# Squares of Y's state on ScalarE, Y's attention terms in a second bank, and new orders behind the GRU

## The diff under test

ScalarE squares three of the four tiles of Y's state instead of none (of X's it still squares two), and the first half of Y's sum at the very end. X's and Y's attention terms get banks of their own; Y's is one that Y's aggregation writes later, which therefore waits for Y's maxima. The four `keep_warm` matmuls between X's first and third aggregation are gone. On VectorE the fourth maximum of X comes straight behind Y's state variance, two of X's reciprocals move behind other work, and the orders of attention and L3 are changed on TensorE, ScalarE, VectorE and GpSimd. The arithmetic stays.

```diff
-        back_banks, es_bank = (x_agg, y_agg), b_hn
+        back_banks, es_banks = (x_agg, y_agg), (b_hn, b_xn)
...
+                        elif kind == "att" and s == Y and t == 0:
+
+                            pe.wait_ge(umax_ready[Y], NT)
...
 
                     pe.wait_ge(r_ready, STEPS)
-                else:
-
-                    pe.wait_ge(umax_ready[X], NT)
+
                 for t in range(NT):
-                    last = nc.tensor.transpose(es_bank[:, cols(t)], ecol[s][:, 0, t:t + 1].to_broadcast([P, P]),
+                    last = nc.tensor.transpose(es_banks[s][:, cols(t)], ecol[s][:, 0, t:t + 1].to_broadcast([P, P]),
...
                 if s == Y and h == 1:
 
-                    pe.wait_ge(umax_ready[Y], NT)
+                    pe.wait_ge(umax_ready[X], NT)
...
             keep_warm(2, X)
             att_agg(X, (0,))
-            keep_warm(3, Y)
             att_bcast(Y)
+            att_agg(X, (1,))
             att_lin_start(Y, 0)
-            att_agg(X, (1,))
-            keep_warm(1, Y)
-            att_agg(X, (2, 3))
+            att_agg(X, (2,))
+            att_agg(X, (3,))
             att_lin_start(Y, 1)
             att_lin(X, 0)
             att_agg(Y, (0,))
+            att_agg(Y, (1,))
+            att_agg(Y, (2,))
             att_lin(X, 1)
-            att_agg(Y, (1, 2, 3))
+            att_agg(Y, (3,))
             l3_agg(X, (0,))
             att_lin(Y, 0)
             att_lin(Y, 1)
             l3_agg(X, (1, 2, 3))
+            l3_lin(X, 0)
             l3_agg(Y, (0,))
-            l3_lin(X, 0)
+            l3_lin(X, 1)
             l3_agg(Y, (1,))
-            l3_lin(X, 1)
             l3_agg(Y, (2, 3))
             l3_lin(Y, 0)
             l3_lin(Y, 1)
...
-            def state_squares(s, h):
-
-                act.wait_ge(res_ready, HT)
-                for t in half(h):
+            def state_squares(s):
+
+                for t in range(act_squares[s]):
+                    act.wait_ge(res_ready[s], t + 1)
                     last = nc.scalar.activation(xo[s][:, t, :], y[s][:, t, :], ACT.Square, accum_out=ssq[s][:, t:t + 1])
-                last.then_inc(state_squared, 1)
+                last.then_inc(squared[s], 1)
...
+            def last_squares(s, h):
+
+                act.wait_ge(y_summed, 1)
+                for t in half(h):
+                    last = nc.scalar.activation(xo[s][:, t, :], y[s][:, t, :], ACT.Square, accum_out=ssq[s][:, t:t + 1])
+                last.then_inc(squared[s], 1)
...
-            step(STEPS - 1, after_hb=[lambda: state_squares(X, 0)], n_first=True)
+            step(STEPS - 1, after_hb=[lambda: state_squares(X)], n_first=True)
             att_logits(X, 0)
             att_logits(X, 1)
             att_exp(X, 0)
             att_exp(X, 1)
+            state_squares(Y)
             att_logits(X, 2)
...
             att_norm(X, 0)
             agg_copy("att", Y, 0)
+            agg_copy("att", Y, 1)
             att_norm(X, 1)
-            agg_copy("att", Y, 1)
             att_squares(Y, 1)
             agg_copy("l3", X, 0)
+            att_norm(Y, 1)
             agg_copy("l3", X, 1)
-            att_norm(Y, 1)
+            l3_norm(X, 0)
             agg_copy("l3", Y, 0)
-            l3_norm(X, 0)
             agg_copy("l3", Y, 1)
+            last_squares(Y, 0)
             l3_norm(X, 1)
             l3_norm(Y, 0)
...
-                    if s == X and h == 0:
-                        r.then_inc(res_ready, 1)
+                    if t < act_squares[s]:
+                        r.then_inc(res_ready[s], 1)
...
-                if s == X:
-                    dve.wait_ge(state_squared, 1)
+                dve.wait_ge(squared[s], 1)
...
-                    out=att[s][:, t, :], in0=att[s][:, t, :], in1=es_bank[:], scale=1.0, scalar=-3e38,
+                    out=att[s][:, t, :], in0=att[s][:, t, :], in1=es_banks[s][:], scale=1.0, scalar=-3e38,
...
             att_max(X, 2)
-            post(Y, between=[lambda: att_inverse(X, 0)])
+            att_inverse(X, 0)
+            y_marks = post_res(Y, 0)
+            y_marks = y_marks + post_res(Y, 1)
+            y_squared = state_squares(Y, y_marks)
+            state_variance(Y, y_squared)
             att_max(X, 3)
+            state_times_wa(Y)
             sum_times_wa(Y)
             att_minus_max(X, 1)
+            attention_terms(Y)
             att_inverse(X, 1)
-            attention_terms(Y)
             att_minus_leaky(X, 1)
             att_max(Y, 0)
             att_inverse(X, 2)
             att_max(Y, 1)
+            att_minus_max(Y, 0)
             att_inverse(X, 3)
-            att_minus_max(Y, 0)
             att_minus_leaky(Y, 0)
             att_max(Y, 2)
             att_max(Y, 3)
@@ -1270,25 +1292,24 @@
             att_minus_leaky(Y, 1)
             att_agg_copy(X, 1)
             att_inverse(Y, 1)
+            att_inverse(Y, 2)
             att_moments(X, 0)
-            att_inverse(Y, 2)
             att_inverse(Y, 3)
             att_moments(X, 1)
+            l3_biased(X, 0)
             att_moments(Y, 0)
+            att_variance(Y, 1)
+            att_norm(Y, 0)
             l3_biased(X, 1)
-            att_norm(Y, 0)
-            att_variance(Y, 1)
             l3_biased(Y, 0)
-            l3_biased(X, 0)
+            l3_biased(Y, 1)
             l3_sum(X, 0)
             l3_squares(X, 0)
-            l3_biased(Y, 1)
             l3_variance(X, 0)
             l3_sum(X, 1)
             l3_squares(X, 1)
             l3_variance(X, 1)
             l3_sum(Y, 0)
-            l3_squares(Y, 0)
             l3_sum(Y, 1)
             l3_variance(Y, 0)
...
             att_weight(X, 0)
             inverse_state_std(Y)
+            att_weight(X, 1)
             norm_state(Y, 0)
-            att_weight(X, 1)
             norm_state(Y, 1)
```

More of the change, by code:

```diff
@@ L178, in gnn_kernel @@
         ecol_ready, umax_ready, nmx_ready = event("ecol_ready"), event("umax_ready"), event("nmx_ready")
-        res_ready, state_squared, att_squared = sem("res_ready"), sem("state_squared"), sem("att_squared")
+        res_ready, squared = event("res_ready"), event("squared")
+        act_squares = (HT, 3)
+        y_summed = sem("y_summed")
         bias3c_ready, weights_centred = sem("bias3c_ready"), sem("weights_centred")
@@ L676, in att_squares @@
                                                 accum_out=ssq[s][:, t:t + 1])
-                last.then_inc(att_squared, 1)
+                last.then_inc(squared[s], 1)
             def att_norm(s, h):
@@ L1070, in state_variance, with post @@
                 dve.wait_ge(dve_done, last)
-                if s == X:
-                    dve.wait_ge(state_squared, 1)
+                dve.wait_ge(squared[s], 1)
                 nc.vector.tensor_scalar(ve[s][:], ssq[s][:], 1.0 / C, LN_EPS, ALU.mult, ALU.add)\
                     .then_inc(var_ready["gru"][s], 1)
[L1076 to L1080, removed]
+            def post(s):
+                last = state_squares(s, post_res(s, 0) + post_res(s, 1))
                 state_times_wa(s)
@@ L1147, in att_variance @@
                 ts = slice(h * HT, (h + 1) * HT)
-                dve.wait_ge(att_squared, 1)
+                dve.wait_ge(squared[s], 2)
                 nc.vector.scalar_tensor_tensor(ve[s][:, ts], ssq[s][:, ts], C * LN_EPS, deg3_c[s][:, ts],
@@ L1180, in l3_sum @@
                 ts = slice(h * HT, (h + 1) * HT)
-                sum_mark[s][h] = tick(nc.vector.tensor_tensor(
-                    y[s][:, ts, :], tiles(lin_banks["l3"][s][h][:])[:, ts, :], x3b[s][:, ts, :], ALU.add))
+                added = nc.vector.tensor_tensor(
+                    y[s][:, ts, :], tiles(lin_banks["l3"][s][h][:])[:, ts, :], x3b[s][:, ts, :], ALU.add)
+                if s == Y and h == 0:
+                    added.then_inc(y_summed, 1)
+                else:
+                    sum_mark[s][h] = tick(added)
             def l3_squares(s, h):
@@ L1190, in l3_variance @@
             def l3_variance(s, h):
-                dve.wait_ge(dve_done, squares_mark[s][h])
+                if s == Y and h == 0:
+                    dve.wait_ge(squared[s], 3)
+                else:
+                    dve.wait_ge(dve_done, squares_mark[s][h])
                 ts = slice(h * HT, (h + 1) * HT)
```

## The program it belongs to

```python
# per graph: x (512 x 128), adj (512 x 512)
x = layernorm(x + relu((norm(adj) @ x) @ kernel))
h = x
for i in range(4):                                   # the GRU
    m = einsum('bjn,bjd->bnd', adj, h @ weight[i])
    h = gru_cell(m, h, w_ih[i], w_hh[i], b_ih[i], b_hh[i])
x = layernorm(x + h * nodemask)                      # the "state"
h = x @ W_pre                                        # attention
logits = leaky_relu((h @ a_snd)[:, :, None] + (h @ a_rec)[:, None, :], 0.2)
att = softmax(where(adj > 0, logits, -1e9), axis=1)  # then masked to 0
x = layernorm(x + att @ h)
z = (D^-1/2 adj D^-1/2 @ x) @ weight + bias          # L3, D = row sums
out = layernorm(x + z)
```

## Where the time went without the edit

| | |
|---|---|
| time, median of 3 runs | 121.64 us (120.79 to 122.87) |
| the profiled execution | 121.84 us; span of the slowest core 120.1 us (cores 118.3 to 120.1) |
| busy, share of the span | TensorE 91%, VectorE 76%, ScalarE 61%, GpSimd 29% |
| chain that ended last | TensorE 72%, VectorE 14%, DMA 3%, GpSimd 3%, ScalarE 2%, issue 2% |
| granted TensorE clock | mean 0.985 to 0.996 by core; core 0: 1.00 in every stretch from 84 to 113.6 us |

### Profiler output for the unedited kernel

How to read it: one execution, slowest core, us unless ns; L and a number is a source line. 1 busy time by engine, 2 the same in 40 slices (tenths; PEclk the granted TensorE clock), 3 DMA queues, 4 the chain that set the end, 5 groups by cost and what they waited for, 6 DMA issues and landing times.

```text
span 120.1 us, 1825 instructions; the slowest of 8 cores (118.3 to 120.1 us)
## 1 busy us (share of the span) xinstructions
PE 109.7 (91%) x534; PEld 88.7 (74%) x534; DVE 91.0 (76%) x318; ACT 73.1 (61%) x160; POOL 35.3 (29%) x58
## 2 busy tenths in 40 slices
PE   5799999999999999999999999999895899999900
PEld 4589987767886778788878888788673588899800
DVE  0145699799898986977989979889899697367660
ACT  4373957836855575774766846774487499633620
POOL 3042287028104004321043310400521554522440
PEclk9999999999999999999999999999999999999998
DMA  2999986000000000000000000000000000000022
GB/s 88 238 264 274 330 310 88 15 0 3 0 0 0 5 0 0 0 0 0 0 0 3 0 5 0 0 0 0 0 0 0 0 8 3 0 0 0 2 86 90
DMA packets 4042, 5.44 MB, mean 45 GB/s; under 512 B 960, under 2 KB 2368, under 8 KB 4032
## 3 DMA queue, kind: packets, MB, share of 16 engines
q1 hardware_dynamic: 4032, 5.33, 15.6%
HBM read 4.80 MB, written 0.52 MB: 44 GB/s over the span
## 4 chain that ended last, share of the span: by engine, by line
PE 72%; DVE 14%; DMA 3%; POOL 3%; ACT 2%; issue 2%; POOLq 1%; DVEq 0%
PE b_u L383 4%; PE b_u L381 4%; PE b_u L382 4%; DMA a_raw_x<-in_adj 3%; PE b_t L375 3%; PE b_r L310 3%; PE b_xn L310 3%; PE b_u L391 3%; PE b_lin L474 3%; PE b_r L381 3%; PE b_r L383 3%; PE b_lin L310 3%; PE b_agg L310 3%; PE b_r L382 3%; PE b_z L381 2%; PE b_z L382 2%
## 5 line engine op out<-in xcount | busy, mean ns | idle before, releaser
L1384 POOL TENSOR_TENSOR hT_lo_y<-hT_y,hT_hi_y 128x512 fp32r<-128x512 f32 x3 | 3.9, 1291 | 19.3 <-ACT hT_hi_y L641 19.3
L724 ACT ACTIVATE ng<-rg,bih 128x512 f32<-128x512 f32 x8 | 5.8, 724 | 5.0 <-DVE rg L1017 4.9
L713 ACT ACTIVATE rg<-b_r,half_b 128x512 f32<-128x512 f32 x8 | 5.5, 690 | 5.0 <-PE b_r L383 4.9
L719 ACT ACTIVATE zg<-b_z,half_b 128x512 f32<-128x512 f32 x8 | 5.5, 689 | 4.3 <-PE b_z L383 4.3
L474 PE MATMUL b_lin<-ones,ident 128*128 128x256 f32 x16 | 6.7, 568 | 1.4 <-POOL exps L1306 1.4
L1384 POOL TENSOR_TENSOR hT_lo_x<-hT_x,hT_hi_x 128x512 fp32r<-128x512 f32 x3 | 3.9, 1289 | 14.1 <-ACT hT_hi_x L641 14.1
L1344 POOL TENSOR_TENSOR rstd_y<-ve_y,exps 128x2 f32<-128x2 f32 x6 | 4.5, 752 | 11.3 <-DVE ve_y L951 6.3
L698 ACT ACTIVATE uT_hi<-b_u 128x512 fp32r<-128x512 f32 x8 | 4.8, 600 | 4.7 <-PE b_u L383 2.7
L1012 DVE SCALAR_TENSOR_TENSOR rg<-rg,hb 128x512 f32<-128x512 f32 x8 | 5.5, 688 | 1.5 <-ACT rg L713 1.5
L381 PE MATMUL b_u<-a_hi_y,hn_hi_y 128*128 128x512 f32 x16 | 6.6, 410 | 0.0
L383 PE MATMUL b_u<-a_hi_y,hn_lo_y 128*128 128x512 f32 x16 | 6.3, 392 | 0.0
(11 more groups left out here) (367 smaller groups left out, 368.2 us busy)
## 6 DMA issues: line engine op xcount, KB each, us to landing
a_raw_x<-in_adj SPq DMA_DIRECT2D x4, 256.0 KB, 4.5
a_raw_y<-in_adj SPq DMA_DIRECT2D x4, 256.0 KB, 7.4
wiht<-in_wiht SPq DMA_DIRECT2D x1, 576.0 KB, 9.1
whht<-in_whht SPq DMA_DIRECT2D x1, 576.0 KB, 9.8
x_x<-in_x SPq DMA_DIRECT2D x1, 256.0 KB, 6.3
x_y<-in_x SPq DMA_DIRECT2D x1, 256.0 KB, 7.8
w1t<-in_w1t SPq DMA_DIRECT2D x1, 256.0 KB, 7.9
out<-xo_x SPq DMA_DIRECT2D x2, 128.0 KB, 1.7
```

The lines of the kernel that those rows point to most:

```text
L713: nc.scalar.activation(rg[:], b_r[:], ACT.Tanh, bias=half_b[:, layer, 0:1], scale=0.25)\
L719: nc.scalar.activation(zg[:], b_z[:], ACT.Tanh, bias=half_b[:, layer, 1:2], scale=0.25)\
L724: nc.scalar.activation(ng[:], rg[:], ACT.Tanh, bias=bih[:, layer, 2:3], scale=0.5)\
L1384: nc.gpsimd.tensor_tensor(hT_lo[s][:], hT[s][:], hT_hi[s][:].bitcast(F32), ALU.subtract)\
```

## Forecast, written ahead of the run

Bound: up to 96.10 us a VectorE and GpSimd chain through Y's state, deviation and attention terms, then TensorE without a gap until 113.5. Sum: 121.6 less 0.6 (end 0 to 0.1) is 121.0 us, range 120.1 to 121.9.

## Timing with the edit

The kernel now needs 0.69% less time.

| | before | changed |
|---|---|---|
| time, median of 20 runs each | 121.69 us (120.79 to 123.10) | 120.91 us (119.74 to 122.47) |
| ratio of the times | | 0.9931, 95% interval 0.9903 to 0.9959 |
| spans of the cores, profiled execution | 118.3 to 120.1 us | 116.5 to 119.6 us |
| from the end of the last GRU step to the end of the span, median of 8 cores | 29.10 us | 27.87 us |

What follows compares the result with a forecast made beforehand.

Steps and rivals of the forecast that it cites:

- the new end: At the end, squares of Y's first half on ScalarE cost what VectorE paid, the two serial deviations stay: 0 to 0.1 us.
- The chain, step by step: VectorE and GpSimd up to 96.10 us: Y's variance at 93.4 instead of 93.77, attention terms at about 94.7 instead of 95.12.
- the second weighting of X: On GpSimd it goes ahead of Y's norm, 95.0 instead of 96.00 us; TensorE aggregates X's tile 1 where it idled or warmed.
- What TensorE kept: TensorE's continuous stretch from 96.10 us runs some 0.8 us earlier by the work left; part is lost again, 0.6 us kept.
- the waits: TensorE, now ahead, waits for Y's last weighting or for tile 2, losing part of the some 0.8 us.
- ScalarE's closed run of exps: ScalarE's logits and exps, back to back from 95.5 to 102.4 us, start only 0.35 us earlier.
- Y's last weighting: At 102.66 us before, it should come at about 102.4; TensorE waits for it or for tile 2.
- the 0.23 us of warming on the chain: On TensorE, ahead of its continuous stretch's remaining work: 0.23 us of warming matmuls leaves the chain, counted as gain.
- The way to slower: TensorE idles about 0.5 us more between 94 and 95.5, granted clock falls: about 123.5 us; slower by over 2%, chance 0.07.
- The half: In the slower case, TensorE's granted clock, 1.00 through this stretch, falls to half.
- the 5 us: In the slower case, how long TensorE's granted clock stays at half: some 5 us.

## Looking back

### Why the number was right, and what it left out

The prediction was 121.0 us; 120.91 was measured, a ratio of 0.9931 (0.9903 to 0.9959).

**Main cause.** Three squares of Y's state moved from VectorE to ScalarE. That shortens the chain of Y's state, variance, deviation and attention terms, which TensorE waits for. Moved alone in the kernel before, they brought 0.45 us of the 0.59 us that the change gains from the end of the last GRU step to the last norm; that kernel took 0.9908 of the time before (0.9866 to 0.9951). With only the squares taken back out of the whole change, 0.41 us of it was lost even on the cores where TensorE's clock held, and with clock lost on others the time was 0.9985 of the time before (0.9935 to 1.0036). All the rest of the change is worth 0.14 us at the last norm, half of it by the new end, and the times do not resolve it. A second gain, 0.64 us behind the last norm, comes by a way that I had not seen: added instructions on ScalarE moved a packet of kind instruction out of the last store (below). The three squares alone brought it whole, but the change without them keeps it (2.15 us from the last norm to the end, 2.17 with them).

**The chain, step by step.** Forecast in core 0's times before: variance 93.4 instead of 93.77, terms 94.7 instead of 95.12, and the second weighting of X (GpSimd's product of x and a reciprocal, which TensorE aggregates) 95.0 instead of 96.00. Measured against the end of the last GRU step: 0.46, 0.45 and 1.01 us earlier. I had not counted that VectorE now takes X's first reciprocal ahead of Y's state and starts that 0.28 us later (1.09 instead of 0.81 us). It cost little: ScalarE is busy with X's exps until it squares, and the variance follows the read of its third square by 0.11 us.

**What TensorE kept.** Forecast: TensorE's stretch without a gap 0.8 us earlier by the work left, with part of it lost again to the weightings, 0.6 us kept. Measured: 0.88 us earlier (the work up to X's third aggregation is done 6.37 us behind the step instead of 7.25), then waits of 0.21 us for X's third weighting, 0.11 for Y's second and 0.05 ahead of the attention product: 0.53 us at the second convolution's (L3's) product for Y's first half, with 0.02 of rounding. I placed the waits at Y's third or last weighting; they came at X's third and Y's second. The second weighting of X, a whole microsecond earlier, therefore brought little. X's third follows the start of Y's terms by 1.81 to 1.82 us before, in the changed kernel and with the squares moved alone, so it moved with Y's terms and not with the second; and with the squares moved alone, the second weighting only 0.44 us earlier, L3's product was just 0.08 us later than in the whole change. ScalarE's closed run of exps began 0.38 us earlier (0.35 forecast), and Y's last weighting came 0.37 us earlier (about 0.26 forecast).

**A step that failed: the 0.23 us of warming on the chain.** I counted taking it off as a gain. With the four warming matmuls put back into the changed kernel the median core reached L3's product at 21.76 us both times: the matmul filled the 0.21 us that TensorE otherwise waited for X's third weighting at that place.

**The new end** (the squares of Y's first half of the output on ScalarE) was forecast at 0 to 0.1 us: 0.07, by putting them back.

**The step that was missing: the stores.** I took the time behind the last norm as unchanged. It fell from 2.81 to 2.17 us on the median core, more than any single edit gave on the chain. In the kernel before, a packet of kind instruction (queue 14, 8 KB) ran among the packets of Y's last store, on all eight cores, and the longer it took, the longer the end (0.55 us and 2.56 us on one core, 0.78 us and 3.17 us on another); in the changed kernel it runs 9.5 to 9.9 us before the end. Four added one-column activations at the start of ScalarE's program in the kernel before did the same (packet 8.7 to 9.0 us before the end, stores 2.18 us, chain unmoved within 0.01 us) and took 0.9958 of the time before (0.9917 to 0.9999). As nothing but ScalarE's program was edited there, I take the packet to be a part of that program; that it is read at a boundary of the program was my assumption, which no run shows. The packet cost nothing up to the last norm, which did not move by more than 0.01 us when the packet did; the store it lengthened by 0.64 us.

So it was partly luck that 121.0 us came so near. My sum had 0.6 us for the chain and nothing for the stores; in the profiles the time behind the last GRU step fell by 0.59 and 0.64 us, together 1.23, while the time of the slowest core fell by 0.84 (0.50 to 1.18). The 1.23 us lies just above that interval; which share of the 0.64 us reaches the slowest core in an ordinary run stays open (the four activations gave 0.5 us, 0.01 to 1.0).

**The way to slower was real, but not in this kernel.** I gave 0.07 to the granted clock falling because the warming is gone, at a price of some 2.5 us. The half is what the trace before shows behind the last matmul (0.50, from 1.8 to 4.7 us behind it); the 5 us were my estimate, and where the clock fell in the middle of the work it stayed down for 3.4 us. In the changed kernel TensorE idles 1.42 us ahead of Y's terms and the clock stays 1.00. With the squares back on VectorE and no warming it idles 1.82 us, and on five of eight cores the clock fell to 0.50 for some 3.4 us, which cost 1.2 to 1.3 us; with the warming back too it stayed 1.00 on all. Doing without the warming is thus safe here only together with the squares. Why three cores kept 1.00 behind the same 1.82 us no run shows.

### What to carry to other kernels

Count from an event inside the kernel that all cores share, not from the span's start: the chain here then repeats to 0.02 us between the cores of a profile, and an edit worth 0.07 us can be read from one profile. The filler in front of a wait was free here, so before crediting its removal, ask what its engine would wait for at that place, and look at the longest idle stretch on every core before taking warming away. Before crediting an earlier input, look at the next one: X's second weighting came 1.01 us earlier, but TensorE then waited for the third. When a change adds or removes instructions, look at where the instruction packets fall against the last store.

### What the runs showed that I had not expected

- One 8 KB instruction packet among the packets of the last store lengthened the kernel's end by 0.64 us (2.81 us against 2.17), and four one-column activations added at the start of ScalarE's program moved it away.
- The granted clock fell to 0.50 behind 1.82 us without a matmul on five of eight cores and held on three; behind 1.42 us it held on all eight.
